# A vision transformer tower on one core: ScalarE instead of VectorE normalises the tokens of the steady part

## The chip, the cores and the metric

The kernel runs on one core of one Trainium2 chip. A core has five engines, each with its own queue of instructions: TensorE (matrix products, called PE in the profile, with its loads of weights as PEld), VectorE (DVE), ScalarE (ACT), GpSimd (POOL) and SyncE (SP, which here only starts DMAs). They meet through semaphores alone: an instruction waits at the head of its engine's queue until the semaphores it names are high enough, and everything behind it on that engine waits too. The metric is the device time of one execution in microseconds.

## The reference, cut to what matters

128 images of 3 x 64 x 64 become 16 patch tokens of 192 values each; a class token is put in front, and one transformer block follows.

```python
h = _L0_tok_ref(x, 16, L0_tok_proj_weight, L0_tok_proj_bias, L0_tok_pinv)     # (128, 16, 192)
h = jnp.concatenate([jnp.broadcast_to(cls_tok, (h.shape[0], 1, h.shape[2])), h], axis=1)
h = h + _L0_attn_ref(_layernorm(h, axis=-1), L0_attn_w_qkv, L0_attn_b_qkv, L0_attn_w_out, L0_attn_b_out)
h = h + _L0_ffn_ref(_layernorm(h, axis=-1), L0_ffn_in_weight, L0_ffn_in_bias, L0_ffn_out_weight)

def _layernorm(x, axis=-1, eps=1e-05):
    m = jnp.mean(x, axis=axis, keepdims=True)
    v = jnp.var(x, axis=axis, keepdims=True)
    return (x - m) / jnp.sqrt(v + eps)
```

Attention has 12 heads of 16 values over the 17 tokens of an image; the FFN has 768 hidden values and a GELU. Everything is float32.

## The kernel before, in words

The images are taken in G = 8 groups of 16, so 256 patch tokens a group, which are TILES = 2 tiles of 128 tokens. The class tokens go beside them in columns of their own. A first part folds the embedding weights and brings in groups 0 to 3 as far as they must be. Then rounds i = 0 to 7 run, written out by hand on each engine, each round with work of several groups at once:

- attention of group i, in two steps s0 = 2i and s1 = 2i + 1: scores on TensorE, maximum (`smax`) and difference (`ssub`) on VectorE (`softmax_top`), exp (`pexp`) on ScalarE, the sum of exp on VectorE (`softmax_sum`), transposes of pexp on TensorE, the copy `pT` on ScalarE, the product with v on TensorE, `context` on VectorE, transposes of that on TensorE, the copy `cT` on ScalarE;
- the projection of group p = i + 1: the first layer norm's tokens `xn1` are turned by TensorE (`turn_group`), ScalarE (`high_1`) and VectorE (`low_1`) split them into two parts `xT`, TensorE projects them, ScalarE writes `kT` and `qT` with their bias (`qk_out`), VectorE masks kT (`masks`);
- the embedding of group a = i + 2 (for i = 2 to 5; TensorE, then `embedded` on VectorE) and its first layer norm: `norm_stats_1(a)` and `norm_1(a)` on VectorE;
- output projection, second layer norm and first half of the FFN of group d = i - 1: h2 and its statistics on VectorE, `xn2` turned by TensorE (`turn_second`), `high_2`, `low_2`, `ffn1` in three parts, GELU and the high part `gl_hi` on ScalarE (`gelu`), the low part `gl_lo` on VectorE (`low_gelu`);
- the second half of the FFN of group i - 2 (`second_ffn`, on tiles gl_hi and gl_lo), and the output (`finished`) on VectorE.

The order within a round is the order of the code of each engine. There are no schedulers or pools: each `wait_ge` is written by hand. In this round's code TensorE does second_ffn(i - 2, 0) near its start, with the GELU parts that ScalarE and VectorE end at that moment: chunks 4 and 5 wait for the third part.

A layer norm goes in three steps. VectorE's `stats` computes mean and variance of each tile (`mv`) and `ve` = variance + eps. GpSimd's `inverse_root` raises ve to -0.5 into `rstd` (L1064); GpSimd otherwise adds the output bias to the tokens (`hb_s`). VectorE's `normalise` (L818) waits for that and writes (x - mean) x rstd, one instruction for each tile of 128x192.

ln1 and ln2 in the code are the first and the second layer norm. The tiles `h_s` and `h2` are kept twice, by the parity of the group; `xn1` and `xn2` once. A few buffers are used again, and the profile names them by their first owner: `wt_s` is also v, the context and the output, `pinv_s` the raw GELU, `d` and `v` are PSUM banks.

Of the kernel before, what the change touches and what calls it, by code (L numbers as in the profile page):

```python
# [21 lines left out]
P = 128  # L22
# [28 lines left out]
def vit_tower(nc, xt, wt, pinvt, pbias, cls, wqkv, bqkv, bv, wout, bout, win, bin_, w2, ident, hmask, v_dram, vcls_dram,  # L51
              out_p, out_c):
    with ExitStack() as ctx:
        def sb(name, shape, dt=F32):
            return ctx.enter_context(nc.sbuf_tensor(name, shape, dt))
# [4 lines left out]
        def sem(name):  # L60
            return ctx.enter_context(nc.semaphore(name))
# [93 lines left out]
        def ffn_bank(g, f):  # L155
# [17 lines left out]
            "act_x1", "act_qk", "act_exp", "act_pt", "act_ct", "act_x2", "act_g", "act_w", "act_gh"))  # L173
        act_cls_x = sem("act_cls_x")

# [5 lines left out]

        pool_rstd, pool_hb, pool_zero, pool_w = map(sem, ("pool_rstd", "pool_hb", "pool_zero", "pool_w"))

# [85 lines left out]
        def _(pe):  # L269
# [177 lines left out]
            def turn_group(p):  # L447
                pe.wait_ge(dve_xn, p + 1)
                if p == 0:
                    pe.wait_ge(dve_h, TILES)  # L450
                if p == 1:
                    pe.wait_ge(dve_lo, p)
                if p == 2:
                    pe.wait_ge(dve_h, TILES * 3)
                if p >= 3:
                    pe.wait_ge(dve_lo2, p - 2)
                turn(turn_bank(p), xn1, 0, 0)
                turn(turn_bank(p), xn1, 1, 1).then_inc(pe_t1, 1)

            def turn_second(d):  # L460
                pe.wait_ge(dve_xn2, d + 1)
# [29 lines left out]
            for i in range(G):  # L491
# [91 lines left out]
                if i == G - 1:  # L583
                    pe.wait_ge(dve_xn2, G)
                    turn(d_ps[0], xn2, 2, 0).then_inc(pe_t2, 1)
# [38 lines left out]
        def _(act):  # L624
# [95 lines left out]
            def high_1(p):  # L720
# [17 lines left out]
            for i in range(G):  # L738
# [57 lines left out]
        def _(dve):  # L796
# [158 lines left out]
            for i in range(G):  # L955
# [31 lines left out]
                stats(lambda t: h2[:, d % 2, t, :], 1, TILES)  # L987
# [152 lines left out]
```

## Time and profile before

| | |
|---|---|
| median of 3 runs | 221.72 us (221.23 to 223.18) |
| the profiled execution | 223.42 us |
| its span, from the first to the last instruction | 221.6 us |
| PE, PEld busy | 207.9 us (94%), 190.0 us (86%) |
| DVE busy | 151.3 us (68%) |
| ACT busy | 105.7 us (48%) |
| POOL busy | 33.9 us (15%) |

All durations below are from the profiled execution. Busy shares are means over the whole span; what a change is worth is to be read from the stretch in which it works. PE's matrix products overlap one another, so that a stretch in which PE is busy all the time is one in which TensorE never stood.

### The profile page before, as it was taken

To read this page: it belongs to the slowest core of one execution; us is meant where nothing else is said; L and a number is where in the kernel's file an instruction comes from. 1 tells how busy PE (TensorE), PEld (TensorE's weight loads), DVE (VectorE), ACT (ScalarE), POOL (GpSimd) and SP (SyncE) were. 2 spreads that over 40 slices of the span, in tenths; PEclk is the share of its full clock that TensorE was granted. 3 is DMA by queue.
4 is the path that set the end of the run, shared out by engine and by line. 5 is a ranking of instruction groups with operands and counts; after the bars stand their busy time and mean duration, and the time that the engine had idled before them with its cause. 6 is when DMAs were issued, how large, how long until landed. Compare 5 with 4: busy or idle time off the path is not lost.

```text
span 221.6 us, 5668 instructions
## 1 busy us (share of the span) xinstructions
PE 207.9 (94%) x2267; PEld 190.0 (86%) x2267; DVE 151.3 (68%) x397; ACT 105.7 (48%) x236; POOL 33.9 (15%) x42
## 2 busy tenths in 40 slices
PE   7999899997779899999999999999999998889994
PEld 3777899895679799999999999999999898779894
DVE  1004388987858696969696969696968788576634
ACT  2002043342515940794079308931894596366470
POOL 9000169230103001300130013000300000101000
PEclk9999999999969999999999999999999999999999
DMA  6998671645432300622220122012200121010011
GB/s 170 350 371 263 221 255 29 183 50 170 45 132 46 29 34 5 182 25 50 47 27 0 37 50 26 1 40 50 24 3 36 38 26 12 0 40 0 0 40 53
DMA packets 35546, 17.52 MB, mean 79 GB/s; under 512 B 27840, under 2 KB 32832, under 8 KB 35520
## 3 DMA queue, kind: packets, MB, share of 16 engines
q1 hardware_dynamic: 34464, 14.77, 26.3%
q10 hardware_dynamic: 1056, 2.38, 3.2%
q8 instruction: 18, 0.29, 0.6%
q14 instruction: 8, 0.07, 0.1%
HBM read 13.88 MB, written 3.27 MB: 77 GB/s over the span
## 4 chain that ended last, share of the span: by engine, by line
PE 62%; DVE 10%; SPq 9%; DMA 8%; ACT 5%; issue 3%; POOL 1%; DVEq 0%; ACTq 0%
PE d L271 40%; PE v L271 7%; SPq L235 5%; PE a_ps L271 5%; PE s_ps L271 4%; DMA wqkv_raw<-wqkv 4%; DMA v_dram<-wt_s 3%; PE a_ps L368 2%; ACT pinv_s L685 2%; PE a_ps L345 2%; SPq L210 2%; SPq L211 2%; DMA vbd<-v_dram 1%; ACT gl_hi L689 1%; PE v L302 1%
## 5 line engine op out<-in xcount | busy, mean ns | idle before, releaser
L1064 POOL TENSOR_TENSOR rstd<-ve,mhalf 128x2 f32<-128x2 f32 (+1 forms) x18 | 12.6, 702 | 169.3 <-DVE ve L812 169.2
L271 PE MATMUL d<-xT,win_s 128*128 128x256 f32 x230 | 29.5, 284 | 1.3 <-DVE wt_s L927 0.8
L271 PEld LDWEIGHTS d<-xT,win_s 128*128 128x128 f32 x230 | 27.6, 188 | 2.6 <-issue 1.0
L919 DVE TENSOR_TENSOR gl_lo<-pinv_s,gl_hi 128x512 fp32r<-128x512 f32 (+1 forms) x26 | 17.6, 681 | 17.6 <-ACT gl_hi L689 17.6
L271 PE MATMUL d<-wf,x_s 128*128 128x192 f32 x156 | 28.0, 331 | 0.9 <-DVE wf L884 0.9
L271 PEld LDWEIGHTS d<-wf,x_s 128*128 128x128 f32 x156 | 25.0, 190 | 2.1 <-DVE wf L884 1.3
L632 ACT ACTIVATE pexp<-ssub 128x408 f32<-128x408 f32 x16 | 8.7, 544 | 37.3 <-DVE ssub L834 37.2
L271 PE MATMUL d<-w_s,gl_hi 128*128 128x384 f32 x90 | 21.2, 350 | 0.7 <-ACT gl_hi L689 0.7
L271 PE MATMUL d<-xT,wqkv_s 128*96 128x256 f32 (+1 forms) x150 | 21.6, 289 | 0.0
L860 DVE TENSOR_SCALAR kbd<-kT,mask_s 96x544 f32<-96x544 f32 x48 | 21.1, 507 | 0.0
L685 ACT ACTIVATE pinv_s<-d,bin_s 128x256 f32<-128x256 f32 x46 | 19.1, 466 | 2.4 <-PE d L271 2.2
L271 PEld LDWEIGHTS d<-xT,wqkv_s 128*96 128x96 f32 x150 | 18.2, 162 | 0.3 <-issue 0.2
L689 ACT ACTIVATE gl_hi<-pinv_s 128x512 fp32r<-128x512 f32 (+1 forms) x26 | 16.2, 623 | 0.8
L271 PEld LDWEIGHTS d<-w_s,gl_hi 128*128 128x128 f32 x90 | 15.2, 189 | 1.3 <-ACT gl_hi L689 1.0
L271 PE MATMUL s_ps<-kbd,qT 96*32 96x102 f32 x512 | 15.8, 262 | 0.3 <-ACT qT L649 0.3
L636 ACT ACTIVATE pT<-a_ps 102x512 f32<-102x512 f32 x15 | 8.9, 594 | 14.8 <-PE a_ps L345 14.8
L271 PE MATMUL a_ps<-vbd,pT 102*32 102x96 f32 x480 | 13.1, 249 | 2.9 <-DMA vbd<-v_dram 2.2
L271 PEld LDWEIGHTS a_ps<-vbd,pT 102*32 102x32 f32 x480 | 9.8, 109 | 5.9 <-issue 3.8
L271 PEld LDWEIGHTS s_ps<-kbd,qT 96*32 96x32 f32 x512 | 12.7, 112 | 1.8 <-issue 1.3
L879 DVE TENSOR_TENSOR wqkv_s<-wqkv_raw,wqkv_s 128x1152 fp32r<-128x1152 f32 x1 | 1.4, 1359 | 17.9 <-ACT wqkv_s L702 17.9
L271 PE MATMUL d<-w_s,gl_lo 128*128 128x192 f32 x90 | 12.2, 271 | 0.0
L271 PEld LDWEIGHTS d<-w_s,gl_lo 128*128 128x128 f32 x90 | 12.2, 190 | 0.0
(124 smaller groups left out, 381.7 us busy)
## 6 DMA issues: line engine op xcount, KB each, us to landing
x_s<-xt SPq DMA_DIRECT2D x6, 768.0 KB, 6.1
wt_s<-wt SPq DMA_DIRECT2D x8, 288.0 KB, 5.1
x_s<-xt ACTq DMA_DIRECT2D x2, 768.0 KB, 4.9
v_dram<-wt_s SPq DMA_DIRECT2D x8, 192.0 KB, 2.0
vbd<-v_dram SPq DMA_DIRECT2D x96, 16.0 KB, 2.0
out_p<-wt_s SPq DMA_DIRECT2D x8, 192.0 KB, 2.0
pinv_s<-pinvt SPq DMA_DIRECT2D x8, 128.0 KB, 5.5
wqkv_raw<-w ACTq DMA_DIRECT2D x1, 576.0 KB, 3.8
```

Of the source, the lines that this page charges most:

```text
L210: sp.dma_start(wt_s[:, k], wt[:, k]).then_inc(w_in[k], 16)
L211: sp.dma_start(pinv_s[:, k], pinvt[:, k]).then_inc(w_in[k], 16)
L235: sp.dma_start(vbd[h * NT:h * NT + NP, g % 2, :, hf, h * DK:(h + 1) * DK], v_dram[g].rearrange("(b t) e -> t b e", t=NP)[:, :, at:at + DK] ...
L271: return pe.matmul(out, lhsT, rhs, start=start, stop=stop)
L345: last = pe.transpose(attn_bank(s)[0:HK, (tl * 2 + hf) * P:(tl * 2 + hf + 1) * P], pexp[:, tl, hf * HK:(hf + 1) * HK], id_s[:, :])
L632: act.activation(pexp[:], ssub[:], ACT.Exp, scale=SCALE).then_inc(act_exp, 1)
L636: act.activation(pT[:, s % 2].rearrange("p a b q -> p (a b q)"), attn_bank(s)[0:HK, :], ACT.Copy).then_inc(act_pt, 1)
L685: last = act.activation(raw[:, m * w:(m + 1) * w], src[:, m * w:(m + 1) * w], ACT.Gelu, bias=bin_s[:, c:c + 1])
L689: act.activation(gl[0][:, chunks[0]:chunks[0] + k, cols], raw[:, 0:k * w].rearrange("p (c n) -> p c n", c=k), ACT.Copy).then_inc(act_gh, 1)
L860: ins = dve.tensor_scalar(kbd[:, :, :, h * NT:(h + 1) * NT].rearrange("p a b t -> p (a b) t"), kT[:].rearrange("p a (b t) -> p (a b) t", t ...
L919: dve.tensor_tensor(gl[1][:, at, cols], gl_raw[:, n % 2, 0:k * w].rearrange("p (c n) -> p c n", c=k), gl[0][:, at, cols].bitcast(F32), ALU ...
L1064: pool.tensor_tensor(rstd[:, ln, at:at + n], ve[:, ln, at:at + n], mhalf[:, 0:n], ALU.pow).then_inc(pool_rstd, 1)
```

## The change

The normalisation of the steady part goes from VectorE to ScalarE: norm_1 for groups a = 3 to 7 and norm_2 for d = 0 to 6. ScalarE's ACTIVATE computes scale x in + bias, so it needs a bias of -mean x rstd. VectorE's `stats` writes the negative mean (`minus`) in one more instruction ahead of ve; GpSimd multiplies it by rstd into `shift`, behind the root and a wait on the root. VectorE keeps the class tokens, groups 0 to 2 of ln1, the early tile and the last group of ln2.

```diff
+            def normalise(xn, src, ln, what):
+                act.wait_ge(pool_rstd, nth[what])
+                for t in range(TILES):
+                    ins = act.activation(xn[:, t, :], src[:, t, :], ACT.Identity, bias=shift[:, ln, t:t + 1],
+                                         scale=rstd[:, ln, t:t + 1])
+                return ins
+
+            def norm_1(a):
+                act.wait_ge(pe_t1, a)
+                normalise(xn1, h_s[:, a % 2], 0, ("ln1", a)).then_inc(act_xn, 1)
+
+            def norm_2(d):
+                if d >= 1:
+                    act.wait_ge(pe_t2, d)
+                normalise(xn2, h2[:, d % 2], 1, ("ln2", d)).then_inc(act_xn2, 1)
...
                 if i in (1, G - 2):
                     qk_out(p, 1)
+                norm_2(d)
                 exp(s1)
...
                 p_out(s1)
                 if emb:
+                    norm_1(a)
                     qk_out(p, 0)
...
-            def stats(src, ln, n, at=0):
-
+            def stats(src, ln, n, at=0, previous=None):
+
+                if previous:
+                    dve.wait_ge(pool_rstd, nth[previous])
...
                 link(ins)
+                dve.tensor_scalar(minus[:, ln, at:at + n], mv[:, ln, at:at + n, 0], -1.0, None, ALU.mult)
                 dve.tensor_scalar(ve[:, ln, at:at + n], mv[:, ln, at:at + n, 1], EPS, None,
...
-                if d >= 1:
-                    dve.wait_ge(pe_t2, d)
-                normalise(lambda t: h2[:, d % 2, t, :], xn2, 1, TILES, ("ln2", d)).then_inc(dve_xn2, 1)
...
-                if emb:
-                    norm_1(a)
...
-                pool.tensor_tensor(rstd[:, ln, at:at + n], ve[:, ln, at:at + n], mhalf[:, 0:n],
-                                   ALU.pow).then_inc(pool_rstd, 1)
+                ins = pool.tensor_tensor(rstd[:, ln, at:at + n], ve[:, ln, at:at + n], mhalf[:, 0:n], ALU.pow)
+                if what[0] == "ln2" and what[1] < G - 1 or what[0] == "ln1" and what[1] >= 3:
+                    chain[0] += 1
+                    ins.then_inc(pool_chain, 1)
+                    pool.wait_ge(pool_chain, chain[0])
+                    ins = pool.tensor_tensor(shift[:, ln, at:at + n], minus[:, ln, at:at + n], rstd[:, ln, at:at + n],
+                                             ALU.mult)
+                ins.then_inc(pool_rstd, 1)
```

The rest of the diff moves the waits with it. TensorE's turns wait for ScalarE's `act_xn` and `act_xn2`. VectorE waits for them before it writes h_s and h2 again, and GpSimd before it writes rstd again; each of these is about a normalisation of the round before or an earlier one.

ScalarE's queue in a steady round (i = 3), from the copy of pT of step s1 to the first GELU. Before:

```order
L636 ACTIVATE pT<-a_ps 102x512 [waits pe_pt]
L649 ACTIVATE qT<-d,bqkv_s 96x16x16 [waits pe_s,pe_qk]
L649 ACTIVATE qT<-d,bqkv_s 96x16x16
L685 ACT_TABLE_LOAD [waits dve_gl,pe_f2]
L685 ACTIVATE pinv_s<-d,bin_s 128x256 [waits pe_f1]
```

And with the change:

```order
L642 ACTIVATE pT<-a_ps 102x512 [waits pe_pt]
L736 ACTIVATE xn<-h_s,shift,rstd 128x192 [waits pool_rstd,pe_t1]
L736 ACTIVATE xn<-h_s,shift,rstd 128x192
L655 ACTIVATE qT<-d,bqkv_s 96x16x16 [waits pe_s,pe_qk]
L655 ACTIVATE qT<-d,bqkv_s 96x16x16
L691 ACT_TABLE_LOAD [waits dve_gl,pe_f2]
L691 ACTIVATE pinv_s<-d,bin_s 128x256 [waits pe_f1]
```

The two instructions of norm_1 stand between pT and qT, ahead of the table load and all of GELU. They wait for pool_rstd, which GpSimd now raises behind the shift.

VectorE's queue in round i = 6, from the statistics of h2 to the difference (`ssub`). Before:

```order
L812 TENSOR_SCALAR ve<-mv 128x2 [waits dve_chain]
L818 TENSOR_SCALAR xn<-h,mv,rstd 128x192 [waits pool_rstd,pe_t2]
L818 TENSOR_SCALAR xn<-h,mv,rstd 128x192
L850 TENSOR_TENSOR wt_s<-a_ps,rinv 128x384 [waits pe_ct,dve_chain,pe_pv]
L831 TENSOR_REDUCE smax<-s_ps 128x24 [waits pe_s]
L834 TENSOR_TENSOR ssub<-s_ps,smax 128x408 [waits act_exp,dve_chain]
```

And with the change:

```order
L838 TENSOR_SCALAR minus<-mv 128x2 [waits dve_chain]
L839 TENSOR_SCALAR ve<-mv 128x2
L877 TENSOR_TENSOR wt_s<-a_ps,rinv 128x384 [waits pe_ct,dve_chain,pe_pv]
L858 TENSOR_REDUCE smax<-s_ps 128x24 [waits pe_s]
L861 TENSOR_TENSOR ssub<-s_ps,smax 128x408 [waits act_exp,dve_chain]
```

The two normalisations with their wait on GpSimd are gone from between ve and context (`wt_s<-a_ps,rinv`). The small instruction on `minus` stands ahead of ve.

## Rows read from the trace of the kernel before

**Rows 1.** Windows: span, then PE, PEld, DVE, ACT, POOL busy (instructions), clock, DMA.

```profile
97.17:119.19 22.02, 22.02 (x273) 20.94 (x276) 17.42 (x46) 12.46 (x28) 2.37 (x3) 1.00 0.23 35
...
182.10:200.00 17.90, 15.33 (x216) 13.83 (x216) 12.54 (x33) 10.11 (x23) 1.24 (x2) 1.00 0.09 18
```

**Rows 2.** Timeline of round 2: start, us, engine, line, what, [idle before <-releaser].

```profile
90.04 0.17 DVE L812 TENSOR_SCALAR ve<-mv 128x2 f32<-128x2 f32 x1
...
90.29 0.69 POOL L1064 TENSOR_TENSOR rstd<-ve,mhalf 128x2 f32<-128x2 f32 x1 [6.03 <-DVE ve L812]
...
91.36 0.59 ACT L636 ACTIVATE pT<-a_ps 102x512 f32<-102x512 f32 x1
...
92.24 0.83 ACT L649 ACTIVATE qT<-d,bqkv_s 96x256 f32<-96x256 f32 x2 [0.29 <-PE d L271]
...
98.07 0.63 ACT L689 ACTIVATE gl_hi<-pinv_s 128x512 fp32r<-128x512 f32 x1
...
98.36 0.82 PEld L271 LDWEIGHTS d<-w_s,gl_hi 128*128 128x128 f32 x5
...
98.73 0.69 DVE L919 TENSOR_TENSOR gl_lo<-pinv_s,gl_hi 128x512 fp32r<-128x512 f32 x1 [0.70 <-ACT gl_hi L689]
...
99.17 0.81 PEld L271 LDWEIGHTS d<-w_s,gl_lo 128*128 128x128 f32 x6
```

**Rows 3.** Groups by form: count, busy us, mean ns, then idle before.

```profile
L685 ACT ACTIVATE pinv_s<-d,bin_s 128x256 f32<-128x256 f32 x46 | 19.1, 466 | 2.4 <-PE d L271 2.2
...
L672 ACT ACTIVATE xT<-v 128x256 fp32r<-128x256 f32 x13 | 4.9, 380 | 3.9 <-PE v L303 3.9
...
L1081 POOL TENSOR_TENSOR hb_s<-h_s,spread 128x384 f32<-128x384 f32 x8 | 8.1, 1014 | 0.0
...
L1093 POOL TENSOR_TENSOR w_s<-wqkv_raw,w_s 128x192 fp32r<-128x192 f32 x6 | 3.6, 638 | 0.0
...
L818 DVE TENSOR_SCALAR xn<-h,mv,rstd 128x192 f32<-128x192 f32 x16 | 5.5, 378 | 4.2 <-POOL rstd L1064 4.1
```

**Rows 4.** Timeline, where ScalarE stands in rounds 1, 2 and 3.

```profile
71.29 1.28 ACT L685 ACT_TABLE_LOAD   x1 [1.38 <-PE d L271]
...
87.69 0.54 ACT L632 ACTIVATE pexp<-ssub 128x408 f32<-128x408 f32 x1 [5.29 <-DVE ssub L834]
...
88.22 0.14 PEld L302 LDWEIGHTS v<-id_s,xn 128*128 128x128 f32 x1
...
103.84 0.60 ACT L636 ACTIVATE pT<-a_ps 102x512 f32<-102x512 f32 x1 [2.41 <-PE a_ps L345]
```

**Rows 5.** Timeline of round 6, from the scores of s1 to ffn1.

```profile
171.70 0.94 PE L271 MATMUL s_ps<-kbd,qT 96*32 96x102 f32 x32
172.24 0.67 DVE L818 TENSOR_SCALAR xn<-h,mv,rstd 128x192 f32<-128x192 f32 x2 [0.89 <-POOL rstd L1064]
...
173.30 0.57 DVE L831 TENSOR_REDUCE smax<-s_ps 128x24 f32<-128x408 f32 x1
...
174.52 0.55 ACT L632 ACTIVATE pexp<-ssub 128x408 f32<-128x408 f32 x1 [2.56 <-DVE ssub L834]
174.53 0.27 PE L303 MATMUL v<-id_s,xn 128*64 128x128 f32 x1
...
175.30 0.38 ACT L672 ACTIVATE xT<-v 128x256 fp32r<-128x256 f32 x1
...
176.88 1.24 PEld L271 LDWEIGHTS d<-xT,win_s 128*128 128x128 f32 x10 [0.71 <-DVE xT L826]
```

**Rows 6.** Timeline of round 7, from the normalisation to ffn1.

```profile
189.40 0.67 DVE L818 TENSOR_SCALAR xn<-h,mv,rstd 128x192 f32<-128x192 f32 x2 [0.88 <-POOL rstd L1064]
...
191.46 0.27 PE L303 MATMUL v<-id_s,xn 128*64 128x128 f32 x1
...
192.46 0.38 ACT L672 ACTIVATE xT<-v 128x256 fp32r<-128x256 f32 x1
...
195.68 1.41 PE L271 MATMUL d<-xT,win_s 128*128 128x256 f32 x10 [0.80 <-DVE wt_s L927]
```

More of the change, by code:

```diff
@@ L87, in vit_tower @@
         rstd = sb("rstd", [P, 2, TILES + 1])
+        shift = sb("shift", [P, 2, TILES + 1])
+        minus = sb("minus", [P, 2, TILES + 1])
         xn1 = sb("xn1", [P, TILES, E])
@@ L173, in vit_tower @@
             "act_x1", "act_qk", "act_exp", "act_pt", "act_ct", "act_x2", "act_g", "act_w", "act_gh"))
-        act_cls_x = sem("act_cls_x")
+        act_cls_x, act_xn, act_xn2 = map(sem, ("act_cls_x", "act_xn", "act_xn2"))
         dve_fold, dve_h, dve_xn, dve_lo, dve_k, dve_val, dve_sub, dve_cx, dve_h2, dve_xn2, dve_lo2, dve_out = map(sem, (
@@ L180, in vit_tower @@
             "dve_ve", "dve_chain", "dve_cls_xn", "dve_cls_lo", "dve_cls_val", "dve_init", "dve_w", "dve_gl"))
-        pool_rstd, pool_hb, pool_zero, pool_w = map(sem, ("pool_rstd", "pool_hb", "pool_zero", "pool_w"))
+        pool_rstd, pool_hb, pool_zero, pool_w, pool_chain = map(sem, (
+            "pool_rstd", "pool_hb", "pool_zero", "pool_w", "pool_chain"))
         ITER = range(-2, G + 1)
@@ L447, in turn_group @@
             def turn_group(p):
-                pe.wait_ge(dve_xn, p + 1)
+                if p < 3:
+                    pe.wait_ge(dve_xn, p + 1)
+                else:
+                    pe.wait_ge(act_xn, p - 2)
                 if p == 0:
@@ L460, in turn_second @@
             def turn_second(d):
-                pe.wait_ge(dve_xn2, d + 1)
+                pe.wait_ge(act_xn2, d + 1)
                 pe.wait_ge(dve_lo, min(d + 3, G))
@@ L583, in _ @@
                 if i == G - 1:
-                    pe.wait_ge(dve_xn2, G)
+                    pe.wait_ge(dve_xn2, 1)
                     turn(d_ps[0], xn2, 2, 0).then_inc(pe_t2, 1)
@@ L601, in _ @@
             second_ffn(G - 2, 0)
-            pe.wait_ge(dve_xn2, G + 1)
+            pe.wait_ge(dve_xn2, 2)
             turn(d_ps[0], xn2, 0, 0)
@@ L891, in embedded @@
                     dve.wait_ge(pool_hb, a - 1)
+                if a >= 5 and t == 0:
+                    dve.wait_ge(act_xn, a - 4)
                 dve.tensor_tensor(h_s[:, a % 2, t, :], embed_bank(a, t)[:, 0:E], pbias_s,
@@ L896, in norm_stats_1 @@
                 dve.wait_ge(dve_h, TILES * (a + 1))
-                stats(lambda t: h_s[:, a % 2, t, :], 0, TILES)
+                stats(lambda t: h_s[:, a % 2, t, :], 0, TILES, previous=("ln1", a - 1) if a >= 1 else None)
             def norm_1(a):
@@ L981, in _ @@
                 dve.wait_ge(pool_hb, d + 1)
+                if d >= 2:
+                    dve.wait_ge(act_xn2, d - 1)
                 for t in range(TILES):
@@ L986, in _ @@
                 dve.wait_ge(dve_h2, TILES * (d + 1))
-                stats(lambda t: h2[:, d % 2, t, :], 1, TILES)
+                stats(lambda t: h2[:, d % 2, t, :], 1, TILES, previous=("ln2", d - 1) if d >= 1 else None)
                 if i == 1:
@@ L1020, in _ @@
                     dve.wait_ge(pool_hb, i + 1)
+                    dve.wait_ge(act_xn2, i - 1)
                     link(dve.tensor_tensor(h2[:, i % 2, 0, :], d_ps[0][:, 0:E], hb_s[:, i % 4, 0, :], ALU.add))
@@ L1034, in _ @@
             low(xT2, d_ps[0], slice(GT, GT + P)).then_inc(dve_lo2, 1)
+            dve.wait_ge(act_xn2, G - 1)
             last_h2 = [h2[:, d % 2, 1, :], h2c[:]]
@@ L1040, in _ @@
             link(ins)
-            stats(lambda t: last_h2[t], 1, 2)
+            stats(lambda t: last_h2[t], 1, 2, previous=("ln2", d - 1))
             low_gelu(G - 2, 2)
@@ L1061, in _ @@
         def _(pool):
+            chain = [0]
             def inverse_root(ln, n, what, at=0):
                 pool.wait_ge(dve_ve, nth[what])
-                pool.tensor_tensor(rstd[:, ln, at:at + n], ve[:, ln, at:at + n], mhalf[:, 0:n],
-                                   ALU.pow).then_inc(pool_rstd, 1)
+                ins = pool.tensor_tensor(rstd[:, ln, at:at + n], ve[:, ln, at:at + n], mhalf[:, 0:n], ALU.pow)
[6 more added lines that the diff above has]
+                ins.then_inc(pool_rstd, 1)
             pool.memset(vbd[:].rearrange("p r b f e -> p (r b f e)"), 0.0).then_inc(pool_zero, 1)
@@ L1075, in _ @@
                 if d >= 0:
+                    if d >= 1:
+                        pool.wait_ge(act_xn2, min(d, G - 1))
                     inverse_root(1, TILES, ("ln2", d))
@@ L1079, in _ @@
                 if a < G:
+                    if a >= 4:
+                        pool.wait_ge(act_xn, a - 3)
                     inverse_root(0, TILES, ("ln1", a))
```

## Prediction

> **What bounds the kernel now.** I read the windows by round first, then the timeline of one steady round, then the timelines of the last two. In the windows [rows 1] TensorE is busy for 22.02 of 22.02 us in a steady round (i = 3; i = 4 and 5 read the same), VectorE for 17.42 and ScalarE for 12.46. TensorE has no gap, so work taken from VectorE buys nothing in those rounds, and whatever makes TensorE stand there is added in full. From 182.10 to 200.00, most of round i = 7, it is different: TensorE is busy 15.33 of 17.90 us. There is no next group to embed, and TensorE waits for chains over VectorE and ScalarE. A faster VectorE can pay only there.
>
> So two places have to be worked out: how near ScalarE is to holding TensorE up in a steady round, and what the normalisation costs the chain in rounds 6 and 7.
>
> **ScalarE in a steady round.** Round i = 2 [rows 2]: ScalarE copies pT at 91.36 (0.59 us), stands 0.29 us for TensorE, takes qT at 92.24, and from there a table load, GELU and copies follow one another up to the last gl_hi of the round, which ends at 98.07 + 0.63 = 98.70. VectorE's last gl_lo starts behind it, at 98.73, and ends at 99.42. TensorE's second FFN loads its five gl_hi tiles from 98.36 in 0.82, so that the fifth, the first that needs this last gl_hi, is loaded at about 98.36 + 4 x 0.164 = 99.02; the six gl_lo loads take 0.81 from 99.17, and the fifth needs the last gl_lo at about 99.71. With a release of 0.05 us (98.70 to 98.73 and a little) the first has 0.27 us to spare and the second 0.24. The whole run from qT to gl_lo thus has **0.24 us of slack**, and the change puts work right in front of it.
>
> **norm_1 on ScalarE** (a = 4 to 7, rounds 2 to 5). No ACTIVATE with a scale taken from a tensor is in the trace, so its price is bounded. An ACTIVATE with a bias from a tensor takes 466 ns at 256 columns, a copy without one 380 [rows 3]: 86 ns for the operand. Such an instruction lets the next one start about 0.1 us before its end (the pair of qT takes 0.83, not 0.93), a pitch of 0.37. The copies give 0.84 ns a column (0.59 us at 512, 0.38 at 256), so at 192 columns the pitch is 0.05 us less, 0.32. Lower bound, if the scale costs nothing: 2 x 0.32 = 0.64. Upper bound, the pitch at 256 columns and 86 ns for the scale: 2 x 0.46 = 0.91. I take 2 x (0.32 + 0.086) = 0.81, since the scale is an operand of the same kind. The Trainium skill ("ScalarE: Activation LUTs", What ACT_TABLE_LOAD costs) puts about 93 ns on each such operand, and by its formula the pair would have an estimated pitch of 0.88; the sum would end 0.28 us later.
>
> When can they start? GpSimd's root runs from 90.29 to 90.98 [rows 2]. VectorE has one small instruction more ahead of `ve`, of ve's kind (0.17 us), less the overlap 0.08. GpSimd has a multiplication of 128x2 more. The root's own 0.69 us is its upper bound; the multiplication kind takes 0.64 us at 192 elements and 1.01 at 384 [rows 3], which leaves 0.27 at none. I take 0.27 (bounds 0.1 and 0.69) and 0.05 for its wait: shift at 91.38. pT lets go of ScalarE at 91.36 + 0.49 = 91.85, so **the shift is hidden** in these rounds, even at 0.69. Then qT starts at 91.85 + 0.81 = 92.66 rather than 92.24: 0.42 us late, bounds 0.25 and 0.52. Less the slack of 0.24 TensorE stands **0.18 us per round** (0.01 to 0.28), in the second FFN one round later, i = 3, 4, 5, 6: four times, +0.7 us (0 to 1.1). Queued behind are also the next xT and exp(s0), and on VectorE the sum of exp and h2, all up to 0.42 us later; ScalarE stands 2.41 us behind exp(s0) for the transposes [rows 4], which hides that. norm_1 in round 1 costs nothing: ScalarE stood 1.38 us before its table load there [rows 4].
>
> **norm_2 in the steady rounds** falls where ScalarE stands 5.29 us before exp(s1), and the turn of these tokens, at 88.22, comes only behind that exp's start [rows 4]: nothing. VectorE gets two pairs of xn back and idles instead.
>
> The Trainium skill's "ScalarE: Activation LUTs" (Rules for kernel authors) says that additions and multiplications belong on VectorE, not on ScalarE. The trace agrees in price: VectorE's xn takes 378 ns [rows 3], my pitch on ScalarE is 406. By that rule the change loses; that is the first rival's ground, below.
>
> **Round 6.** Now [rows 5] VectorE stands 0.89 us for the root, normalises (172.24), and only then come context, maximum (173.30), difference, and exp at 174.52. Afterwards context doesn't wait for the root, and the maximum waits only for the scores, 171.70 + 0.94 = 172.64. It starts at 172.69, and exp can start 0.6 us earlier, at 173.92. ScalarE must have done norm_2 by then: xn's 172.24, plus 0.08 and 0.32 for the shift, plus 0.81, is 173.45; with 0.69 for the shift 173.82. So exp isn't held. But xT needs the turned tokens, whose last transpose ends at 174.53 + 0.27 = 174.80, as before, behind other work of TensorE. xT moves from 175.30 to 174.85, and ffn1 at 176.88, which stood for VectorE's xT, comes **0.45 us earlier**. That h2 is up to 0.2 us late on entry goes into the wait for the scores.
>
> **Round 7.** Now [rows 6] VectorE stands 0.88 us for the root, normalises at 189.40, xT is at 192.46 and ffn1, which stood for VectorE, at 195.68. Afterwards norm_2 ends on ScalarE at 189.40 + 0.08 + 0.32 + 0.81 = 190.61, and VectorE, without root and xn, has the difference before that: ScalarE is last now, and exp follows at once. But the last transpose of xn2 ends at 191.46 + 0.27 = 191.73, where TensorE's own FFN puts it. xT follows at 191.78, 0.68 us earlier; the early statistics have one small instruction more, 0.08. **0.6 us earlier.** Behind round 7 normalise stays on VectorE.
>
> **Sum.** -0.45 - 0.60 + 0.70 = -0.35 us, with bounds -1.05 and +0.05. The profiled execution took 223.42 us at a span of 221.6; the median of the runs is 221.72, 1.70 lower. I take the difference off the median: 221.72 - 0.35 = 221.4.
>
> **The rivals.**
> *TensorE is held up every round* (the other side): norm_1 makes qT late by d, and the time is 221.72 - 1.05 + 4 x (d - 0.24). It is slower than before from d = 0.50, and by over 1% from d = 1.05. For it: the run has 0.24 us to spare. Against: my upper bounds give d = 0.52. If the pair doesn't overlap, at 0.55 each, and the shift comes 0.1 us after pT, d = 0.81 and the time is 223.0. Chance of ending above 222.3: 0.12, of which 0.07 lies above 223.9 by something unseen.
> *The last rounds give more.* If everything behind moves up with VectorE, both waits and both pairs are won: 0.89 + 0.67 and 0.88 + 0.67, 3.11 us, and without a stall in the steady rounds the time is 218.6. For it: VectorE's standing is in front of what TensorE waited for. Against: the transposes stand behind TensorE's own work. Chance 0.10.
> *It does nothing*, both effects under 0.3: 221.7. That lies in the forecast's own range. The forecast, with this, has 0.78.
>
> **How the numbers follow.** 1% is 2.2 us, about what a measurement of this kernel can tell from no change. Faster by over that is the second rival: 0.10. Slower 0.07, within it 0.83. The likeliest case's own range is 220.6 to 222.3. The range reaches halfway into both rivals, and takes in that the runs before spread from 221.23 to 223.18: 219.9 to 223.2.
>
> **What would show it.** Right: xn ACTIVATEs near 0.50 us; qT 0.4 us later behind pT; in the second FFN of rounds 3 to 6 a stand of TensorE of 0.1 to 0.3 us behind gl_hi or gl_lo, rounds of 22.2 us; ffn1 of round 6 0.45 us nearer to its round's start. Wrong: steady rounds still at 22.02 (pair cheaper or slack larger), rounds over 22.5 (pair or shift dearer), or exp(s1) of round 6 standing for GpSimd.

## The result, and the profile after

| | before | with the change |
|---|---|---|
| median | 221.89 us (16 runs) | 223.56 us (16 runs) |
| ratio | | 1.0059, 95% interval 1.0036 to 1.0082 |
| the profiled execution, and its span | 223.42, 221.6 us | 222.08, 220.3 us |
| DVE, ACT busy | 151.3, 105.7 us | 146.5, 116.5 us |

The kernel became 0.6% slower, where 0.15% faster was forecast; it lies within 1%, but above the range. Ratios and intervals, here and below, are taken over the fast runs and are not the quotients of the medians beside them, which would be 1.0075 here. The two profiled executions can't be set against each other as wholes: in some executions of either kernel TensorE's granted clock drops ahead of round 2, which makes them 1 to 3 us longer, and the trace of before is one of those, near 62 us (the last section shows it). An execution whose mean clock is at least 0.996 is called undisturbed below. So the traces are compared behind the start of round 2's second FFN, where the clock is 1.00 in both.

Windows of the changed kernel, in the columns of [rows 1] and over the same stretches:

```profile
97.17:119.19 22.02, 22.02 (x269) 20.79 (x268) 16.64 (x44) 13.92 (x32) 2.74 (x5) 1.00 0.20 32
182.10:200.00 17.90, 16.02 (x195) 14.53 (x192) 12.21 (x34) 11.65 (x27) 1.43 (x3) 1.00 0.06 16
```

VectorE has 0.78 us less to do in such a stretch and ScalarE 1.46 more. TensorE's own busy time of 22.02 hides a short stand, since products whose ends are modelled overlap it; the loads of weights fell from 20.94 to 20.79 in the same time. So a stretch in which PE is busy all the time is no proof that TensorE never stood, in the kernel before either. From 182.10 on the changed kernel is 0.8 us further in its program, so that row isn't the same work.

Timeline of the changed kernel in round 2, which answers to [rows 2]:

```profile
88.46 0.16 DVE L839 TENSOR_SCALAR ve<-mv 128x2 f32<-128x2 f32 x1
...
88.77 0.69 POOL L1094 TENSOR_TENSOR rstd<-ve,mhalf 128x2 f32<-128x2 f32 x1 [5.77 <-DVE ve L839]
...
89.53 0.20 POOL L1099 TENSOR_TENSOR shift<-minus,rstd 128x2 f32<-128x2 f32 x1
...
89.71 0.59 ACT L642 ACTIVATE pT<-a_ps 102x512 f32<-102x512 f32 x1
...
90.19 0.98 ACT L736 ACTIVATE xn<-h_s,shift,rstd 128x192 f32<-128x192 f32 x2
...
91.07 0.82 ACT L655 ACTIVATE qT<-d,bqkv_s 96x256 f32<-96x256 f32 x2
...
96.77 0.95 PEld L274 LDWEIGHTS d<-w_s,gl_hi 128*128 128x128 f32 x5
...
96.85 0.63 ACT L695 ACTIVATE gl_hi<-pinv_s 128x512 fp32r<-128x512 f32 x1
...
97.64 0.92 PEld L274 LDWEIGHTS d<-w_s,gl_lo 128*128 128x128 f32 x6
```

The pair xn starts 0.48 us behind pT, and the shift, done at 89.73, was there before: hidden. The pair holds ScalarE from 90.19 to 91.07, a **pitch of 0.88**. qT starts 1.36 us behind pT; it was 0.88 in [rows 2], so it is **0.48 us late**. The last gl_hi of the round started 0.29 us ahead of TensorE's first gl_hi load (98.07 and 98.36 in [rows 2]); now it starts 0.08 behind it. The five loads take 0.95 for 0.82, and the six of gl_lo 0.92 for 0.81: TensorE stands.

Groups by form, in the columns of [rows 3]:

```profile
L736 ACT ACTIVATE xn<-h,shift,rstd 128x192 f32<-128x192 f32 x14 | 6.9, 540 | 13.4 <-POOL shift L1099 13.4
L655 ACT ACTIVATE qT<-d,bqkv_s 96x256 f32<-96x256 f32 x15 | 6.2, 463 | 0.5 <-PE d L274 0.5
...
L736 ACT ACTIVATE xn<-h_s,shift,rstd 128x192 f32<-128x192 f32 x10 | 4.9, 541 | 0.0
...
L1094 POOL TENSOR_TENSOR rstd<-ve,mhalf 128x2 f32<-128x2 f32 x16 | 11.4, 715 | 143.0 <-DVE ve L839 143.0
L1099 POOL TENSOR_TENSOR shift<-minus,rstd 128x2 f32<-128x2 f32 x12 | 2.4, 197 | 0.9
```

The 13.4 us ahead of norm_2's xn (from h) are no loss: ScalarE stood there before too, for ssub, as the 5.29 us of [rows 4] show. norm_1's xn (from h_s) never waited.

Timeline of round 6, which answers to [rows 5]:

```profile
168.77 0.36 DVE L956 TENSOR_TENSOR wt_s<-d,wt_s 128x192 f32<-128x192 f32 x1
...
169.25 1.18 PEld L274 LDWEIGHTS d<-xT,wqkv_s 128*96 128x96 f32 x10 [0.25 <-issue]
...
171.27 0.94 PE L274 MATMUL s_ps<-kbd,qT 96*32 96x102 f32 x32
...
171.93 0.20 POOL L1099 TENSOR_TENSOR shift<-minus,rstd 128x2 f32<-128x2 f32 x1
...
172.22 0.99 ACT L736 ACTIVATE xn<-h,shift,rstd 128x192 f32<-128x192 f32 x2 [0.69 <-POOL shift L1099]
172.28 0.58 DVE L858 TENSOR_REDUCE smax<-s_ps 128x24 f32<-128x408 f32 x1 [0.20 <-PE s_ps L274]
...
173.51 0.55 ACT L638 ACTIVATE pexp<-ssub 128x408 f32<-128x408 f32 x1 [0.31 <-DVE ssub L861]
...
174.42 0.38 ACT L678 ACTIVATE xT<-v 128x256 fp32r<-128x256 f32 x1
...
176.00 1.25 PEld L274 LDWEIGHTS d<-xT,win_s 128*128 128x128 f32 x10 [0.26 <-DVE xT L853]
```

Behind the scores all went as written: the maximum starts at the scores' end (1.01 us behind their start; it was 1.60 in [rows 5]), exp waits for ssub and not for GpSimd, and ffn1's stand for xT fell from 0.71 to 0.26. From the scores' start to ffn1 it is 4.73 us for 5.18, exactly the 0.45 of the forecast. But ahead of the scores there is a new stand of 0.25 us: the K projection's loads start only behind VectorE's wt_s of `finished`, which hands back the bank (169.13, and the loads 0.12 later).

Timeline of round 7, which answers to [rows 6]:

```profile
189.28 0.99 ACT L736 ACTIVATE xn<-h,shift,rstd 128x192 f32<-128x192 f32 x2 [2.83 <-POOL shift L1099]
...
190.17 0.53 ACT L638 ACTIVATE pexp<-ssub 128x408 f32<-128x408 f32 x1
...
191.02 0.38 ACT L678 ACTIVATE xT<-v 128x256 fp32r<-128x256 f32 x1
...
194.25 1.43 PE L274 MATMUL d<-xT,win_s 128*128 128x256 f32 x10 [0.90 <-DVE wt_s L956]
```

I read five marks in each trace: TensorE's first gl_hi load of the second FFN in rounds 2 (S2) and 6 (S6), the first load of ffn1 in rounds 6 and 7 (F6, F7), and the end of the span. In before they stand at 75.25, 164.38, 176.88, 195.65 and 221.6; the experiments' are read in the same way. "Mean round" is a third of the time from S3 to S6.

| us | mean round | S2 to S6 | S6 to F6 | F6 to F7 | F7 to end | S2 to end |
|---|---|---|---|---|---|---|
| before | 22.01 | 89.13 | 12.50 | 18.77 | 25.95 | 146.35 |
| changed | 22.28 | 90.04 | 12.39 | 18.22 | 26.08 | 146.73 |
| e3 norm_2 only | 22.12 | 89.54 | 12.00 | 18.16 | 26.09 | 145.79 |
| e4 norm_1 only | 22.29 | 90.05 | 12.91 | 18.87 | 26.07 | 147.90 |
| e5 before, 48 bytes | 22.11 | 89.55 | 12.43 | 18.80 | 26.09 | 146.87 |
| e6 changed, tiles last | 22.27 | 89.97 | 12.45 | 18.19 | 25.95 | 146.56 |
| e7 e3, tiles last | 22.01 | 89.23 | 12.04 | 18.08 | 25.97 | 145.32 |
| e8 e6 without scale | 22.07 | 89.40 | 12.30 | 18.19 | 25.93 | 145.82 |
| e11 rounds 6, 7 only | 22.01 | 89.21 | 12.04 | 18.08 | 25.92 | 145.25 |

### The profile page after: what moved, and what is told of

Same layout as the page of the kernel before. It is cut to its first block, busy times and chain, and to the rows that moved or that the text cites. A ratio compares the mean times of both kernels' runs of the same rounds, so it can differ in the third digit from the quotient of the medians.

```text
span 220.3 us, 5724 instructions
## 1 busy us (share of the span) xinstructions
PE 207.3 (94%) x2267; PEld 188.7 (86%) x2267; DVE 146.5 (67%) x391; ACT 116.5 (53%) x260; POOL 36.1 (16%) x54
## 4 chain that ended last, share of the span: by engine, by line
PE 64%; SPq 10%; DVE 8%; DMA 7%; ACT 6%; issue 3%; POOL 0%; ACTq 0%; DVEq 0%; POOLq 0%
PE d L274 42%; PE v L274 7%; SPq L238 6%; PE a_ps L274 5%; PE s_ps L274 4%; DMA wqkv_raw<-wqkv 3%; DMA v_dram<-wt_s 3%; PE a_ps L348 2%; ACT pinv_s L691 2%; PE a_ps L371 2%; SPq L214 2%; SPq L213 2%; ACT gl_hi L695 1%; PE v L305 1%; PE v L306 1%
## 5 line engine op out<-in xcount | busy, mean ns | idle before, releaser
L274 PE MATMUL d<-xT,win_s 128*128 128x256 f32 x230 | 30.0, 285 | 0.9 <-DVE wt_s L956 0.9
L274 PEld LDWEIGHTS d<-xT,win_s 128*128 128x128 f32 x230 | 28.1, 188 | 2.2 <-issue 1.1
L887 DVE TENSOR_SCALAR kbd<-kT,mask_s 96x544 f32<-96x544 f32 x48 | 22.0, 524 | 0.0
L274 PE MATMUL s_ps<-kbd,qT 96*32 96x102 f32 x512 | 15.1, 255 | 0.3 <-ACT qT L655 0.3
L736 ACT ACTIVATE xn<-h,shift,rstd 128x192 f32<-128x192 f32 x14 | 6.9, 540 | 13.4 <-POOL shift L1099 13.4
L274 PEld LDWEIGHTS s_ps<-kbd,qT 96*32 96x32 f32 x512 | 12.2, 109 | 1.8 <-issue 1.3
L274 PE MATMUL d<-w_s,gl_lo 128*128 128x192 f32 x90 | 12.7, 275 | 0.0
```

Of the source, the lines that this page charges most:

```text
L274: return pe.matmul(out, lhsT, rhs, start=start, stop=stop)
L736: ins = act.activation(xn[:, t, :], src[:, t, :], ACT.Identity, bias=shift[:, ln, t:t + 1], scale=rstd[:, ln, t:t + 1])
L887: ins = dve.tensor_scalar(kbd[:, :, :, h * NT:(h + 1) * NT].rearrange("p a b t -> p (a b) t"), kT[:].rearrange("p a (b t) -> p (a b) t", t ...
```

## The experiments

Ratios are to the kernel before on the same chip, with 95% intervals. Each group of four ran on a chip of its own: e1 to e4, e5 to e8, e9 to e12, e13 to e16.

**e1 and e2: both kernels again.** No edit.

> The kernel before, unchanged, for a second trace and the spread of its runs. The changed kernel's profiled execution (222.08 us) is the fastest of its 16 runs and the one of the kernel before (223.42) among its slowest, so the two traces shown don't stand for the medians. Theory A (clock): the slow executions of this kernel are those whose TensorE clock was lowered once near 64 us (a granted clock of 0.992 in the mean), behind TensorE's wait for the DMA into vbd; then undisturbed executions have a span near 219.8 us, 1.8 below a time of 221.6. Theory B (the change alone): a trace at full clock differs from the first only by noise below 0.5 us.

> The changed kernel, unchanged, for a second trace. If the difference to before is made by the steady rounds alone, rounds are again 22.28 us (before: 22.02) and the last stretch from ffn1 of round 6 is as in the first trace, and the trace's other 1.5 us over the fastest execution lie ahead of 75 us, in the DMA part. Ratio to before 1.005 to 1.008.

e1: 221.56 us, 0.9991 (0.9955 to 1.0028). Its trace has the drop of the clock again; its nine undisturbed executions have a median span of 219.7 us, as theory A says. e2: 223.78 us, 1.0065 (1.0033 to 1.0097). The slowdown is there again, with rounds of 22.28 and 146.77 us from S2 to the end; S2 itself stands at 74.13 for 73.57, which is nearly all by which this span is longer than the first trace's.

**e3: norm_2 alone on ScalarE; e4: norm_1 alone.** e3 takes norm_1 back, e4 norm_2, each with its waits:

```diff
# e3, ScalarE and VectorE
-                    norm_1(a)
+                if emb:
+                    norm_1(a)
# e4, ScalarE and VectorE
-                norm_2(d)
+                if d >= 1:
+                    dve.wait_ge(pe_t2, d)
+                normalise(lambda t: h2[:, d % 2, t, :], xn2, 1, TILES, ("ln2", d)).then_inc(dve_xn2, 1)
```

> norm_2 on ScalarE, norm_1 back on VectorE: no new work in front of qT and GELU. Theory 1 (the price of the change is norm_1 ahead of GELU, 0.25 us in each of 4 rounds): steady rounds at 22.02 us, no stand of TensorE for gl_hi or gl_lo in rounds 3 to 6, round 6 and 7 as short as in the changed kernel or shorter; 1.3 to 2.0 us faster than the changed kernel and 0.3 to 1.0 us faster than before (ratio 0.995 to 0.999). Theory 2 (the loss comes from GpSimd's longer chain or from the first rounds): still as slow as the changed kernel, ratio over 1.003.

> norm_1 on ScalarE, norm_2 back on VectorE. Theory 1: steady rounds at 22.28 us and nothing won in rounds 6 and 7, so 0.5 to 1.0 us slower than the changed kernel: ratio to before 1.006 to 1.012. Theory 2 (the loss comes with norm_2): as fast as before, 0.998 to 1.002.

e3: 222.18 us, 1.0015 (0.9979 to 1.0051). e4: 224.48 us, 1.0124 (1.0072 to 1.0176), from six executions. The stalls belong to norm_1 and the gains to norm_2: e4 has rounds of 22.29, 0.41 us more in round 6 and nothing gained in round 7; e3 gains 0.50 and 0.61 us there, near the forecast's 0.45 and 0.60. But e3 has rounds of 22.12, not 22.01, with no stand of TensorE that a moved instruction explains, and its ratio lies above the 0.995 to 0.999 of theory 1. What e3 shares with the changed kernel is two new tiles of 24 bytes a row, declared ahead of nearly everything that TensorE reads.

**e5: the kernel before with two unused tiles; e6: the changed kernel with its tiles declared last.**

```diff
# e5
         rstd = sb("rstd", [P, 2, TILES + 1])
+        gap_0 = sb("gap_0", [P, 2, TILES + 1])
+        gap_1 = sb("gap_1", [P, 2, TILES + 1])
# e6
-        shift = sb("shift", [P, 2, TILES + 1])
-        minus = sb("minus", [P, 2, TILES + 1])
...
         first_s = sb("first_s", [EH, 1])
+        shift = sb("shift", [P, 2, TILES + 1])
+        minus = sb("minus", [P, 2, TILES + 1])
```

> The kernel before, with two unused tiles of the size of shift and minus declared where the change declares them, so that xn1, xn2, xT1, xT2 and all behind them lie where they lie in the changed kernel. No instruction is changed. Theory L (layout): TensorE reads the moved tiles more slowly. In all variants with the two tiles ffn1's 30 matrix products took 3.79 us instead of 3.73 in the chain, and the steady round of the variant with norm_2 alone was 22.12 instead of 22.02. Then this kernel has ffn1 at 3.79, rounds of 22.10 to 22.14, and is 0.5 to 0.9 us slower than before (ratio 1.002 to 1.004). Theory M (the 0.06 us come from the other engines' order, e.g. VectorE's masks beside ffn1): 3.73, 22.02, ratio 0.999 to 1.001.

> The changed kernel with shift and minus declared behind all other tiles, so that xT1, xT2 and the rest lie as in the kernel before. Theory L: ffn1 at 3.73 again, rounds of 22.18 (22.02 and the stand behind GELU), and 0.5 to 0.9 us faster than the changed kernel, ratio to before 1.001 to 1.004. Theory M: no change, rounds 22.28, ratio 1.005 to 1.008.

e5: 222.62 us, 1.0046 (1.0013 to 1.0080), with not one instruction changed. e6: 221.75 us, 1.0003 (0.9974 to 1.0032). The loads of one ffn1, timeline rows of TensorE in before, e5 and e6:

```profile
92.93 3.59 PEld L271 LDWEIGHTS d<-xT,win_s 128*128 128x128 f32 x30
```

```profile
91.95 3.65 PEld L273 LDWEIGHTS d<-xT,win_s 128*128 128x128 f32 x30
```

```profile
91.27 3.59 PEld L274 LDWEIGHTS d<-xT,win_s 128*128 128x128 f32 x30
```

So the place of the tiles is a cost of its own, and the instructions of the change by themselves give no change that the medians can tell; e6's trace has them at +0.21 us from S2 to the end. In the steady rounds e6's 22.27 equals the changed kernel's 22.28, where theory L expected 22.18: once ScalarE holds the round, TensorE's own 0.10 us more is no longer seen there. Of S2 to the end the place costs the kernel before 0.52 us (e5), the changed one 0.17.

**e7: e3 with the tiles last; e8: e6 with norm_1 without its scale.** e7's edit is e6's on e3. In e8:

```diff
-                normalise(xn1, h_s[:, a % 2], 0, ("ln1", a)).then_inc(act_xn, 1)
+                act.wait_ge(pool_rstd, nth[("ln1", a)])
+                for t in range(TILES):
+                    ins = act.activation(xn1[:, t, :], h_s[:, a % 2, t, :], ACT.Identity, bias=shift[:, 0, t:t + 1])
+                ins.then_inc(act_xn, 1)
```

> norm_2 alone on ScalarE, tiles declared last. Theory L: rounds at 22.02, rounds 6 and 7 as short as in the variant with norm_2 alone, and 0.6 to 1.2 us faster than before (ratio 0.995 to 0.998), faster than both kernels. Theory M: as the variant with norm_2 alone, 1.000 to 1.002.

> As the changed kernel with the tiles last, but norm_1 on ScalarE leaves the scale out (bias only), so the tokens of the first layer norm of groups 3 to 7 are not scaled by the inverse root. That takes the price of one tensor operand off each of the two instructions ahead of qT and GELU. If the stand of TensorE in the second FFN is d less the slack, with d = the pair's pitch less 0.40, the pair falls from 0.88 to about 0.70 us, d from 0.48 to 0.30 and the stand from about 0.2 to 0.05 us a round: rounds of 22.05 to 22.10, and 0.4 to 0.6 us faster than the changed kernel with the tiles last. If the pair isn't what holds TensorE up, rounds don't change.

e7: 221.19 us, 0.9977 (0.9950 to 1.0004). Its trace is the forecast's without the stalls: rounds of 22.01, round 6 shorter by 0.46, round 7 by 0.69, S2 to the end 1.03 less. e8: 220.98 us, 0.9955 (0.9928 to 0.9983). Timeline of ScalarE in e8, which answers to pT, xn and qT of the changed kernel above:

```profile
89.66 0.59 ACT L642 ACTIVATE pT<-a_ps 102x512 f32<-102x512 f32 x1
90.14 0.80 ACT L744 ACTIVATE xn<-h_s,shift 128x192 f32<-128x192 f32 x2
90.83 0.83 ACT L655 ACTIVATE qT<-d,bqkv_s 96x256 f32<-96x256 f32 x2
```

Without the scale the pair has a pitch of 0.69; qT is 1.17 behind pT, 0.29 late. By the slack of 0.24 TensorE should stand 0.05 us a round: the rounds are 22.07 for 22.01. With 0.48 late it should be 0.24: e6 has 22.27. **The slack of 0.24 us holds at both sizes.**

The K projection of round 6 goes by another release. Timeline rows of VectorE, ScalarE and TensorE at the entry of round 6, in before:

```profile
164.78 0.69 DVE L919 TENSOR_TENSOR gl_lo<-pinv_s,gl_hi 128x512 fp32r<-128x512 f32 x1 [0.70 <-ACT gl_hi L689]
...
166.93 0.55 ACT L632 ACTIVATE pexp<-ssub 128x408 f32<-128x408 f32 x1
...
168.04 0.57 DVE L840 TENSOR_REDUCE ssum<-pexp 128x24 f32<-128x408 f32 x1
...
169.19 0.36 DVE L927 TENSOR_TENSOR wt_s<-d,wt_s 128x192 f32<-128x192 f32 x1
...
169.67 1.19 PEld L271 LDWEIGHTS d<-xT,wqkv_s 128*96 128x96 f32 x10
```

And in e6:

```profile
164.31 0.69 DVE L948 TENSOR_TENSOR gl_lo<-pinv_s,gl_hi 128x512 fp32r<-128x512 f32 x1 [0.70 <-ACT gl_hi L695]
...
168.73 0.36 DVE L956 TENSOR_TENSOR wt_s<-d,wt_s 128x192 f32<-128x192 f32 x1
...
169.20 1.19 PEld L274 LDWEIGHTS d<-xT,wqkv_s 128*96 128x96 f32 x10 [0.28 <-issue]
```

VectorE works without a pause from the last gl_lo to the last wt_s, 4.41 us from start to start in before and 4.42 in e6, and the loads start 0.12 and 0.11 behind the end of wt_s. Exp (pexp) is not what makes it late: in before it ends at 167.48, and its sum starts only when VectorE comes to it, at 168.04. Counted from S6, the last gl_lo starts at 0.40 us in before, at 0.66 in e8 and at 0.80 in e6, and the K projection at 5.29, 5.55 and 5.69: both are later by 0.26 in e8 and by 0.40 in e6. So **this release has no slack**: the K projection waited for wt_s in the kernel before already, and takes over in full what gl_lo is late.

**e9 to e12.** e9 is e5 and e10 the changed kernel, each with a further tile of 16 bytes, which makes the shift 64; e12 is the changed kernel a third time. e11 has norm_2 on ScalarE for d = 5 and 6 alone, tiles last:

```diff
# e9, e10
+        gap_2 = sb("gap_2", [P, 4])
# e11
+LATE = 5
...
-                norm_2(d)
+                if d >= LATE:
+                    norm_2(d)
...
-                    norm_1(a)
```

> The kernel before with three tiles that nothing uses, behind the inverse root: the two of 24 bytes a row that e5 had, and one of 16, so that everything allocated behind them begins 64 bytes further on instead of 48. No instruction differs. e5, with 48 bytes, gave a load of a first-FFN group as 3.65 us for 3.59, a mean round of 22.11 for 22.01 and a ratio of 1.0046. If what costs is that 48 is no multiple of 64 (the theory), this kernel has the loads at 3.59, rounds at 22.01 and a ratio of 0.998 to 1.002. If any shift costs, or the tiles themselves do, it has 3.65, 22.11 and about 1.004.

> The changed kernel with its tiles where it has them, and one more tile of 16 bytes a row behind them that nothing uses, which makes the shift of all that lies behind 64 bytes. If a 64-byte step is what counts, it goes as e6, in which the two tiles were declared last: loads 3.59, from the second FFN of round 2 to the end about 146.6 us, a ratio of 1.000 to 1.003. If the distance does not matter but the place does, it goes as the changed kernel: loads 3.65, 146.75, a ratio of about 1.006.

> The version that the reasons point to. norm_2 goes to ScalarE with the shift for the last two groups alone (the normalisations in the entry of round 6 and in round 7), norm_1 stays on VectorE everywhere, the tiles are declared last. If the gains of e7 are those of rounds 6 and 7 and the steady rounds give nothing either way, the rounds before 6 last 22.01 us, round 6 from its second FFN to the next first FFN 12.04 for 12.50 and round 7's first FFN to the next 18.1 for 18.77, from the second FFN of round 2 to the end 145.3 for 146.3; a ratio of 0.995 to 0.998. If the entry of round 6 gains only because the earlier rounds were changed too, round 6 stays at 12.5 and the ratio is 0.998 to 1.000.

> The changed kernel once more, beside e10 on the same chip, for the difference that 16 bytes make. If the place of the tiles is part of its cost, it is 0.3% to 0.5% above e10: a ratio of 1.004 to 1.008 against the kernel before, with first-FFN loads at 3.65. If not, the two have one time.

On this chip the kernel before had a median of 222.06 us. e9: 222.39 us, 0.9980 (0.9943 to 1.0018). e10: 222.49 us, 0.9991 (0.9957 to 1.0025). e12: 223.16 us, 1.0021 (0.9978 to 1.0065), wide enough to hold both theories. The undisturbed executions of e10 and e12 have medians of 222.48 and 222.45 us, so the 16 bytes more gave nothing; what parts the two whole medians is that the clock dropped in 6 of e12's 12 executions and in 1 of e10's. In e9's trace the ffn1 loads take 3.61 or 3.62 us and a round 22.07: between before and e5, so 64 bytes don't restore the old times, and my rule fell. S2 to the end is 146.63 in e9 and 146.74 in e10 (loads 3.62, a round 22.28).

e11: 221.24 us, 0.9960 (0.9925 to 0.9996). It came out as expected at each mark. Timeline rows of TensorE in e11, F6 and F7:

```profile
176.10 1.24 PEld L275 LDWEIGHTS d<-xT,win_s 128*128 128x128 f32 x10 [0.26 <-DVE xT L855]
...
194.18 1.24 PEld L275 LDWEIGHTS d<-xT,win_s 128*128 128x128 f32 x10 [1.08 <-issue]
```

With S6 at 164.06 that is 12.04 and 18.08 us. The gains of rounds 6 and 7 need nothing of the change in the earlier rounds. This version is 0.4% faster than the kernel before, with an interval that ends just under 1; its undisturbed executions have a median of 220.76 us, for 221.70 of the kernel before and 222.45 of the changed one on the same chip.

**e13 to e16.** e13 has one unused tile of 128 bytes in e5's place. e14 has e5's 48 bytes behind xT2, so that xn and xT stay where they were. e15 is e6 and e16 the changed kernel, now on one chip.

```diff
# e13
+        gap_0 = sb("gap_0", [P, 32])
         xn1 = sb("xn1", [P, TILES, E])
# e14
+        gap_0 = sb("gap_0", [P, 2, TILES + 1])
+        gap_1 = sb("gap_1", [P, 2, TILES + 1])
         qT = sb("qT", [EH, 2, 2, QW])
```

> The kernel before with one unused tile of 128 bytes a row behind the inverse root, in place of e5's 48 and e9's 64. No instruction differs. The loads of a first-FFN group were 3.59 us with no shift, 3.65 with 48 bytes and 3.61 with 64, a round 22.01, 22.11 and 22.07. If the cost follows the start address in steps of 128 bytes, this one has 3.59 and 22.01 and a time within 0.2% of before. If every shift off the old place costs, it has 3.61 or more, 22.07 or more and 0.2% to 0.4%.

> The kernel before with e5's 48 bytes behind the turned tokens xT1 and xT2 instead of in front of xn1, so that xn and xT keep their places and only what is declared behind them (qT, kT, kbd, vbd, pT, cT, h2, gl) is shifted. If it is the first FFN's reading of xT from a shifted place that costs, its loads are back at 3.59 and a round at 22.01 to 22.04. If the operands behind it cost, the round stays at 22.07 to 22.11.

> e6 again (the changed kernel, shift and minus declared last), this time on the same chip as the changed kernel itself, which it never shared. If the place of the two tiles is part of the change's time, it is 0.5 to 0.8 us below the changed kernel beside it: a ratio of 0.999 to 1.002.

> The changed kernel beside e15. By the place of the tiles: first-FFN loads 3.65 against 3.59, 0.5 to 0.8 us above e15, a ratio of 1.003 to 1.007. If place does not matter on one chip, the two have one time.

| | median us | ratio | ffn1's 30 loads | mean round | S2 to end |
|---|---|---|---|---|---|
| e13 | 221.65 | 0.9995 (0.9962 to 1.0028) | 3.62 | 22.07 | 146.63 |
| e14 | 222.31 | 1.0040 (1.0004 to 1.0076) | 3.59 | 22.04 | 146.56 |
| e15 | 222.18 | 1.0018 (0.9987 to 1.0049) | 3.59 | 22.27 | 146.55 |
| e16 | 222.79 | 1.0056 (1.0030 to 1.0082) | 3.65 | 22.28 | 146.72 |

On one chip the medians of the changed kernel with its tiles in either place are 0.6 us apart, 222.79 and 222.18, as expected; but the two intervals overlap from 1.0030 to 1.0049, so this pair alone doesn't show it. All undisturbed executions together do: a median of 222.65 us for the changed kernel (29 executions), 221.76 with its tiles last (e6 and e15, 21 executions) and 221.59 for the kernel before (105). So the instructions cost about 0.17 us, and the place of the tiles 0.89. e14 brings ffn1's loads back to 3.59, so their cost does come from where xn or xT lie; but the round stays 0.03 longer and the whole 0.4% slower, while S2 to the end is only 0.21 us longer. e13's loads are still slow at 128 bytes, while its total is that of before, where its theory of any shift had 0.2% to 0.4%. So no rule of distance fits both the loads and the totals.

## Why the prediction was wrong, point by point

**The slack of qT's run, 0.24 us: right** for the second FFN, at two sizes of the lateness (e6 and e8), within 0.02 us.

**The pair on ScalarE, 0.81 us: mis-sized, it is 0.88.** e8 splits it. Without the scale one instruction has a pitch of 0.345 where I had 0.32 from 256 columns; the scale adds 0.095 where I had 0.086. Twice both is the 0.07. It was inside my bounds of 0.64 and 0.91. The Trainium skill's "ScalarE: Activation LUTs" (What ACT_TABLE_LOAD costs) gave an estimate of 0.88, and here the trace agrees with it to the last digit.

**The shift: hidden in the steady rounds, as said.** It took 0.20 us, I had 0.27.

**qT's lateness, 0.42: it is 0.48**, by that 0.07 of the pair alone. So **"TensorE stands 0.18 us per round"** is 0.26 (22.27 - 22.01 in e6), four times: 0.32 us of the miss. From S2 to S3 e6 takes 23.16 us for 23.11, 0.05 more; this isn't norm_1's, as e7 and e11, which have norm_1 on VectorE, take 23.21 and 23.19.

**"That h2 is up to 0.2 us late on entry goes into the wait for the scores": this step failed.** The gain behind the scores in round 6 is exactly the 0.45 of the forecast. But ahead of the scores stands the K projection, which waits for the bank that VectorE's last wt_s of `finished` gives back; VectorE is late there because its last gl_lo is, which waits for ScalarE's last gl_hi, and it has no pause between the two. That release has nothing to spare, so it is late by 0.40 where the second FFN is late by 0.26: 0.14 us of the miss, once. I had counted one slack for everything that queues behind qT, and this release has none.

**Round 7, -0.60: right.** It was 18.22 us for 18.77 in the changed kernel and 18.19 in e6, so 0.55 and 0.58. With the steady rounds undisturbed it is 0.69 (e7).

**The sum.** Forecast for S2 to the end: -0.35. e6, the instructions alone, shows 146.56 - 146.35 = +0.21. The terms give 0.32 + 0.05 + 0.14 + 0.02 = 0.53 of the 0.56 between them. So the first rival's ground, TensorE held up every round, was the right mechanism for this part and nearer than I put it: with 0.14 for the K projection its formula is even at d = 0.47 (4 x 0.23 + 0.14 = 1.06), not at 0.50, and d was 0.48.

**What the prediction had no term for: the place of the new tiles.** I read the two declarations as free. Their 48 bytes ahead of xn and xT cost the changed kernel 0.17 us from S2 to the end and 0.89 us in the undisturbed medians. Set against the kernel before, the forecast was -0.35 us; the instructions alone gave +0.17 and the place of the tiles +0.89, together 222.65 for 221.59. With its tiles last the kernel's medians are 221.75 and 222.18 us, 1.0003 and 1.0018, inside the range and "within 1%" as forecast. With its tiles in front they are 223.56, 223.78, 223.16 and 222.79: the first two left the range and the last two did not. So the place, more than the stalls, made the miss, and the drops of the clock did the rest: the undisturbed median of the 16 executions in the result, 222.82 us, still lies inside.

**What stays open.** From S2 to the end the traces show 0.38 us of the change's time (146.73 - 146.35). Of the 0.89 us for the place of the tiles that leaves 0.72 ahead of S2, where single executions differ by as much (S2 at 73.57 and 74.13 in the changed kernel's undisturbed traces, 73.54 in e6), so no trace says where. Nor is it shown what sets how often the clock drops. Its mean was under 0.996 in 23 of 52 executions of the changed kernel, in 29 of 134 of the kernel before and in 3 of 24 of e6 and e15; but it was so in 11 of 24 of e7 and e11 too, whose tiles are also last, and in 1 of 12 of e10, whose tiles are in front. Which operand besides xn and xT pays for its place, and why, the runs don't show.

## What to carry to other kernels

When an engine with little slack gets work, list every release that its run gives, and to whom, and work out a slack for each: here one had 0.24 us and another none, and the second decided the entry of a stage. Put the work only into the stages where its gain was worked out (e11: rounds 6 and 7 alone, 0.9960), as the steady rounds could only lose. And declare new tiles behind all others, or time the old kernel with the same tiles unused beside it, before a difference of half a per cent is put down to instructions.

## What the runs showed of the hardware

**The start of a tile in SBUF changes what TensorE's products cost.** Nothing but the place differs between before, e5, e9, e13 and e14: the 30 loads of ffn1 take 3.57 or 3.59 us unshifted, 3.65 shifted by 48 bytes, 3.61 to 3.62 by 64 and by 128, and 3.57 or 3.59 again with xn and xT in place (e14); the products of such a group take 3.80 us in before and 3.85 in e5. A round is 22.01, 22.11, 22.07, 22.07 and 22.04.

**A round that is held by ScalarE hides that.** The changed kernel has 22.27 to 22.29 with either layout.

**TensorE's granted clock dropped behind a stand, and the length of the stand doesn't tell when.** Windows and timeline of TensorE in the kernel before:

```profile
60.00:62.00 2.00, 0.00 (x0) 0.00 (x0) 1.59 (x5) 0.82 (x2) 0.70 (x1) 1.00 0.73 122
62.00:64.00 2.00, 1.85 (x61) 1.88 (x64) 0.56 (x1) 0.00 (x0) 0.00 (x0) 0.70 0.74 292
64.00:66.00 2.00, 2.00 (x20) 1.68 (x12) 1.43 (x3) 0.24 (x1) 0.00 (x0) 0.50 0.00 0
```

```profile
62.15 0.94 PE L271 MATMUL a_ps<-vbd,pT 102*32 102x96 f32 x32 [2.20 <-DMA vbd<-v_dram]
...
62.80 1.64 PE L271 MATMUL s_ps<-kbd,qT 96*32 96x102 f32 x32
```

And the same place in the changed kernel:

```profile
61.63 0.87 PE L274 MATMUL a_ps<-vbd,pT 102*32 102x96 f32 x32 [1.54 <-DMA vbd<-v_dram]
62.29 0.96 PE L274 MATMUL s_ps<-kbd,qT 96*32 96x102 f32 x32
```

TensorE stood 2.20 us for the DMA of vbd. The granted clock was 1.00 until 62, 0.70 in the next 2 us and 0.50 in the 2 behind them, the lower of the two levels (1.2 for 2.4 GHz), and the scores took 1.64 us. In the changed kernel's trace TensorE stood 1.54 us at the same place, the clock stayed at 1.00 and the same 32 products took 0.96. Other traces don't part so: the stand for vbd was 1.87 us in e2 and 1.74 in e4, and the clock stayed at 1.00; it was 1.74 in e16 too, and there it fell to 0.50 between 64 and 66 us. In e15 and e11 it fell elsewhere, to 0.50 in 24 to 26 and in 54 to 56 us. Medians of the kernel before with and without such a drop differ by 1.1 to 2.6 us between the four groups of runs (223.70 and 221.52 beside e1 to e4).
